# Down-projection weight forms, one pair of row blocks per four attention steps instead of five, through three raw buffers instead of two, the raw weights centred by GpSimd instead of ScalarE

### What is the reference?

```python
# x: (8, 2048, 2048) f32, one sequence per core
xn = layernorm(x) * ln_scale + ln_bias
Q, K, V = (proj(W) for W in (Wq, Wk, Wv))        # 16 heads of 128, 16 global tokens in front
attn = softmax(Q K^T / sqrt(128) + mask)         # band of 256 keys plus the global tokens
x = layernorm(x + (attn V) Wo^T + x)
W = (wq - 128.0) * scale[:, None]                # for gate, up and down; wq is int32 in 0..255
h = silu(x Wg^T) * (x Wu^T)                      # 5632 hidden columns
x = layernorm(x + h Wd^T)
```

### Which lines change?

The centring of an item moves from ScalarE to GpSimd, behind the issue of the next item's load. The items are spaced by four steps instead of five, so that they lie in steps 10 to 185 instead of 10 to 229. `WR` has a third buffer, at an address that the input stage has left by then, and a load waits for the store of the item three before it instead of two. The amount of work in an item is unchanged.

```diff
@@ -262,7 +262,7 @@
     XQ = [[sb("XQ%d%d" % (kh, tc), 56 + 8 * kh + 16 * tc, 4096, BF16) for tc in range(2)] for kh in range(2)]
     XS = {1: sb("XS1", 88, 4096, BF16), 6: sb("XS6", 96, 4096, BF16), 7: sb("XS7", 104, 4096, BF16)}
     XST = [sb("XST%d" % i, (88, 92, 200, 116)[i], D, BF16) for i in range(4)]
-    WR = [sb("WR%d" % i, 160 + 4 * i, 2048, BF16) for i in range(2)]
+    WR = [sb("WR%d" % i, (160, 164, 196)[i], 2048, BF16) for i in range(3)]
     WX = [sb("WX%d" % i, 184 + 3 * i, 1536, BF16) for i in range(2)]
 
     HA = sb("HA", 148, 16 * 1024, BF16)
@@ -828,10 +827,8 @@
 
     def v_item(v, n, o):
 
-        r, x = WR[n % 2], WX[n % 2]
+        r, x = WR[n % 3], WX[n % 2]
         q = [r[:, j * 512:(j + 1) * 512] for j in range(4)]
-        if o == 0:
-            return
         if o == 1:
             v.wait_ge(S["wi_centred"].h, S["wi_centred"].of(n))
             if n >= 2:
@@ -1230,8 +1227,8 @@
             past = s - (END_AT[("o", 7, 3)] + 9)
             if 0 <= past < 8 and past % 2 == 0:
                 v_token_form(v, 0, XF_ORDER[0][past // 2])
-            if ITEM0 <= s < ITEM0 + 5 * NITEM:
-                v_item(v, (s - ITEM0) // 5, (s - ITEM0) % 5)
+            if ITEM0 <= s < ITEM0 + 4 * NITEM:
+                v_item(v, (s - ITEM0) // 4, 1 + (s - ITEM0) % 4)
             if s == N_O - 2:
                 v_centre_gu(v, 0)
             if s == N_O - 1:
@@ -1296,8 +1293,6 @@
                     a.wait_ge(sc_done.h, sc_done.of(i - 3))
                 ex_done.inc(a.activation(P[i % 3][:, lo:272], bank[:, 144 + lo:416], AF.Exp,
                                          bias=nmax[i % 4][:, :], accum_out=rsum[i % 4][:, :]), i)
-            if ITEM0 <= s < ITEM0 + 5 * NITEM and (s - ITEM0) % 5 == 0:
-                s_item_centre(a, (s - ITEM0) // 5)
             for tt in range(NT):
                 end = END_AT[("o", tt, 3)]
                 if s == end + 3:
@@ -1338,14 +1333,6 @@
                     a.wait_ge(S["v2_st%d" % (8 + ti)].h, S["v2_st%d" % (8 + ti)].of(0))
                 o3c_done.inc(a.activation(acc(p, ep, 2, ti), B[SETS[(7 * ep + 1) % 2][ti]][:, :], AF.Copy),
                              (p, ep, ti))
-
-    def s_item_centre(a, n):
-        s = S["wr_ld%d" % (n % 2)]
-        a.wait_ge(s.h, s.of(n))
-        if n == 0:
-            a.wait_ge(init.h, init.of("zp"))
-        r = WR[n % 2]
-        S["wi_centred"].inc(a.activation(r[:, :], r[:, :], AF.Identity, bias=nzp[:, :]), n)
 
     def s_n2(a, tt):
         a.wait_ge(r2_done.h, r2_done.of(tt))
@@ -1431,10 +1418,18 @@
 
         if n < 2:
             g.wait_ge(nm_done.h, nm_done.of(NT - 1))
+        elif n == 2:
+            g.wait_ge(tr_done.h, tr_done.of(31))
         else:
-            s = S["wr_st%d" % (n % 2)]
-            g.wait_ge(s.h, s.of(n - 2))
-        S["wr_ld%d" % (n % 2)].inc(g.dma_start(out=WR[n % 2][:, :], in_=wd_in[n // 22, n % 22]), n, 16)
+            s = S["wr_st%d" % (n % 3)]
+            g.wait_ge(s.h, s.of(n - 3))
+        S["wr_ld%d" % (n % 3)].inc(g.dma_start(out=WR[n % 3][:, :], in_=wd_in[n // 22, n % 22]), n, 16)
+
+    def g_item_centre(g, n):
+        s = S["wr_ld%d" % (n % 3)]
+        g.wait_ge(s.h, s.of(n))
+        r = WR[n % 3]
+        S["wi_centred"].inc(g.tensor_scalar(r[:, :], r[:, :], -ZP, None, ALU.add), n)
 
     def g_u(g, p, ep, ti):
 
@@ -1514,8 +1508,12 @@
             if h + 2 <= 15:
                 g_wqk(g, h + 2)
             for n in range(NITEM):
-                if (5 * n + 6) // 16 == h:
+                if (4 * n + 1) // 16 == h:
                     g_item(g, n)
+                    if n >= 1:
+                        g_item_centre(g, n - 1)
+                    if n == NITEM - 1:
+                        g_item_centre(g, n)
             if h == 2:
                 g.wait_ge(nm_done.h, nm_done.of(NT - 1))
                 S["wo_ld3"].inc(g.dma_start(out=WO[3][:, :], in_=wo_in[3]), 3, 16)
@@ -1528,8 +1526,8 @@
             if h == 14:
                 g.wait_ge(chain.h, chain.of(("k", 14, 3)))
                 g.wait_ge(chain.h, chain.of(("kg", 14)))
-                for i in range(2):
-                    g.wait_ge(S["wr_st%d" % i].h, S["wr_st%d" % i].of(NITEM - 2 + i))
+                for n in range(NITEM - 3, NITEM):
+                    g.wait_ge(S["wr_st%d" % (n % 3)].h, S["wr_st%d" % (n % 3)].of(n))
                 S["wo_ld2"].inc(g.dma_start(out=WO[2][:, :], in_=wo_in[2]), 2, 16)
         for tt in range(NT):
             if tt == 9:
@@ -1636,8 +1634,8 @@
         S["wx_st%d" % (n % 2)].inc(s.dma_start(out=dst[4:7, :, cols].rearrange("f p k -> p f k"),
                                                in_=WX[n % 2][:, :].rearrange("p (f k) -> p f k", f=3)), n, 16)
         s.wait_ge(wi_done.h, wi_done.of((n, 4)))
-        S["wr_st%d" % (n % 2)].inc(s.dma_start(out=dst[0:4, :, cols].rearrange("f p k -> p f k"),
-                                               in_=WR[n % 2][:, :].rearrange("p (f k) -> p f k", f=4)), n, 16)
+        S["wr_st%d" % (n % 3)].inc(s.dma_start(out=dst[0:4, :, cols].rearrange("f p k -> p f k"),
+                                               in_=WR[n % 3][:, :].rearrange("p (f k) -> p f k", f=4)), n, 16)
 
     def sp_wf(s, p, m):
 
@@ -1671,7 +1669,7 @@
         for tt in range(2, NT):
             sp_x(s, tt)
         for step in range(8, 4 * 60 + 8):
-            n, r = divmod(step - ITEM0 - 5, 5)
+            n, r = divmod(step - ITEM0 - 4, 4)
             if r == 0 and 0 <= n < NITEM:
                 sp_item(s, n)
             gr, r = divmod(step - 8, 4)
@@ -1706,8 +1704,8 @@
         sp_x2(s, NT - 1)
         for i in range(4):
             s.wait_ge(S["x2_st%d" % i].h, S["x2_st%d" % i].of((12, 9, 15, 14)[i]))
-        for i in range(2):
-            s.wait_ge(S["wr_st%d" % i].h, S["wr_st%d" % i].of(NITEM - 2 + i))
+        for n in range(NITEM - 3, NITEM):
+            s.wait_ge(S["wr_st%d" % (n % 3)].h, S["wr_st%d" % (n % 3)].of(n))
         for m in range(84):
             sp_wf(s, 0, m)
             if m == 7:
```

More of the change, by code:

```diff
@@ L302, in build_nc @@
     mhalf = small("mhalf", 1, F32)
-    nzp = small("nzp", 1, F32)
     nmax = [small("nmax%d" % i, 1, F32) for i in range(4)]
@@ L1496, in pool @@
         init.inc(g.memset(mhalf[:, :], -0.5), "mhalf")
-        init.inc(g.memset(nzp[:, :], -ZP), "zp")
         g.memset(PG[0][:, :], 0.0)
```

### Where does the old version spend its time?

One profiled execution on the slowest core, in us unless ns is written; L12 is line 12 of the kernel. 1 busy time (PEld: TensorE's weight loads), 2 busy tenths in 40 slices (PEclk: granted clock), 3 DMA queues, 4 the chain that ended last, 5 costly groups with the idle time before them and its releaser, 6 DMA issues.

```text
span 2853.4 us, 44260 instructions; the slowest of 8 cores (2831.1 to 2853.4 us)
## 1 busy us (share of the span) xinstructions
PE 2696.1 (94%) x13553; PEld 1264.5 (44%) x13553; DVE 1738.5 (61%) x3418; ACT 701.7 (25%) x1254; POOL 291.6 (10%) x441
## 2 busy tenths in 40 slices
PE   2799999999997899999999999999899999999995
PEld 1445445445443344444444444444344444444442
DVE  4547666666666656566666663446567666752937
ACT  2324444444443221222222221000122222210001
POOL 1100000000000001100000000213100000001524
PEclk9899999999999999999999999999999999999998
DMA  7345665465466355654444445767855665555755
GB/s 185 114 69 126 147 144 133 114 142 129 113 137 163 131 177 182 206 96 89 89 87 85 86 95 173 203 161 174 150 115 116 134 131 119 119 140 150 212 165 198
DMA packets 128287, 392.17 MB, mean 137 GB/s; under 512 B 10304, under 2 KB 65472, under 8 KB 105024
## 3 DMA queue, kind: packets, MB, share of 16 engines
q0 software_dynamic: 29776, 166.21, 33.1%
q1 hardware_dynamic: 98288, 223.14, 23.7%
HBM read 444.36 MB, written 94.37 MB: 189 GB/s over the span
## 4 chain that ended last, share of the span: by engine, by line
PE 84%; DVE 5%; DMA 5%; issue 3%; ACT 2%; POOL 1%; DVEq 0%; ACTq 0%; POOLq 0%; SPq 0%
PE bank L509 37%; PE bank L654 16%; PE bank L412 11%; PE bank L444 8%; PE bank L425 7%; DMA XB<-x 2%; DMA wfsp<-WR 2%; PE bank L544 1%; PE bank L583 1%; DMA WGU<-wgu 1%; DMA WR<-wd 1%; DVE bst L722 1%; ACT P L1297 1%; PE bank L389 1%; DVE nmax L1047 1%
## 5 line engine op out<-in xcount | busy, mean ns | idle before, releaser
L509 PE MATMUL bank<-XS,WS 128*128 128x512 bf16 x2112 | 498.6, 379 | 1.8 <-ACT SVC L1372 1.8
L412 PE MATMUL bank<-xnT,WQK 128*128 128x512 bf16 x2048 | 476.8, 382 | 7.3 <-DVE xnT L799 7.3
L654 PE MATMUL bank<-WF,HF 128*128 128x512 bf16 x1584 | 344.0, 379 | 2.7 <-DVE HF L1073 2.7
L509 PE MATMUL bank<-XQ,WS 128*128 128x512 bf16 x1408 | 335.8, 382 | 8.1 <-DVE WS L869 4.8
L509 PE MATMUL bank<-XQ,WGU 128*128 128x512 bf16 x1408 | 333.6, 380 | 0.0
L509 PEld LDWEIGHTS bank<-XS,WS 128*128 128x128 bf16 x2112 | 206.4, 98 | 251.6 <-issue 3.8
L412 PEld LDWEIGHTS bank<-xnT,WQK 128*128 128x128 bf16 x2048 | 199.3, 98 | 222.9 <-issue 14.8
L869 DVE TENSOR_TENSOR WS<-WGU 128x1024 bf16<-128x1024 bf16 x440 | 288.4, 689 | 0.2 <-DVE WGU L827 0.2
L911 DVE TENSOR_TENSOR TC<-bank,SVC 128x512 f32<-128x512 f32 x88 | 60.9, 692 | 322.4 <-ACT SVC L1372 322.4
L654 PEld LDWEIGHTS bank<-WF,HF 128*128 128x128 bf16 x1584 | 154.4, 98 | 191.3 <-issue 6.3
L425 PE MATMUL bank<-WV,xnT 128*128 128x512 bf16 x1024 | 238.4, 384 | 0.0
(11 more groups left out here) (134 smaller groups left out, 2906.5 us busy)
## 6 DMA issues: line engine op xcount, KB each, us to landing
WGU<-wgu POOLq DMA_DIRECT2D x88, 1024.0 KB, 9.3
WF<-wfsp SPq DMA_DIRECT2D x140, 512.0 KB, 4.3
WR<-wd POOLq DMA_DIRECT2D x44, 512.0 KB, 5.5
wfsp<-WR SPq DMA_DIRECT2D x44, 512.0 KB, 3.3
wfsp<-WX SPq DMA_DIRECT2D x44, 384.0 KB, 3.7
XB<-x SPq DMA_DIRECT2D x16, 1024.0 KB, 6.2
WQK<-wqk POOLq DMA_DIRECT2D x16, 1024.0 KB, 12.4
XO<-x SPq DMA_DIRECT2D x16, 1024.0 KB, 5.0
```

What stands on the lines that cost most here:

```text
L412: ins = t.matmul(bank[:, :], w, xnT[:, m * T + b * 512:m * T + (b + 1) * 512], start=start, stop=stop)
L509: ins = t.matmul(bank[:, :], w[:, m * 128:(m + 1) * 128], xv[:, :, m * 128:(m + 1) * 128], start=fresh and m == 0, stop=m == 7, skip_group ...
L654: ins = t.matmul(B[banks[ti]][:, :], h_form(p, ep, k, gg, jj, ti), WF[p][kib][:, j * 512:(j + 1) * 512], start=fresh and gg == 0 and jj == ...
```

### How fast was the old version?

| | before |
|---|---|
| time, median of 3 runs | 2858.09 us (2855.44 to 2860.22) |
| the profiled execution's time | 2854.89 us |
| its span on the slowest core (core 7) | 2853.4 us |
| spans of the 8 cores | 2831.1 to 2853.4 us |
| mean granted TensorE clock of the cores | 0.984 to 0.987 |
| TensorE busy | 2696.1 us (94%) |
| VectorE busy | 1738.5 us (61%) |
| ScalarE busy | 701.7 us (25%) |
| GpSimd busy | 291.6 us (10%) |
| chain that ended last: TensorE's share | 84% |

### What was expected?

TensorE was taken to bound the kernel, through its idle time in the attention and the clock lost around it. Gains of 14 us (holes) and 11 us (heads 12 to 14), less 3, made 22 us: 2836 us, between 2822 and 2852.

### Did it help?

Run time went up by 6.0%.

| | before | changed |
|---|---|---|
| time, median | 2858.09 us | 3029.59 us (3026.66 to 3032.45, 4 runs) |
| ratio to before, 95% interval | | 1.0601 (1.0582 to 1.0619) |
| span of the profiled execution, slowest core | 2853.4 us | 3026.4 us |
| spans of the 8 cores | 2831.1 to 2853.4 us | 2989.9 to 3026.4 us |
| mean granted clock of the cores | 0.984 to 0.987 | 0.967 to 0.973 |

The changed kernel is 6.0% slower, about 171 us, on every core. Executions in which one die ran at a lower clock are left out of all ratios here.

A forecast was written before the change was run, and what follows sets the result against it.

The forecast's parts named there:

- What binds the kernel, and where: Whole kernel: TensorE bounds it, so only its idle time in the attention counts, and the clock lost around it.
- The duration of a pass: GpSimd's centring of an item's 2048 elements: at most 5.5 us, within the 14 us or so of four steps.
- I take 3 us for both: Heads 0 to 11: 3 us lost to GpSimd delaying VectorE and to the first item being wanted a step earlier.
- 8 us of clock: Attention: clock regained as TensorE's idle time goes, 5.4 us around two holes, some 2.5 us in heads 12 to 14.
- The two holes at the starts of heads: Heads 0 to 11: TensorE's holes of 4.35 and 4.45 us both go with three buffers, 14 us with their clock.
- The gain in heads 12 to 14: Items leave heads 12 to 14: 8.6 us less TensorE idle time and some 2.5 us of clock, about 11 us.
- The way to the other side: Heads 0 to 11: late or slowing GpSimd passes stall TensorE 1 us per item, giving 2880 us; chance of slower 0.06.

### Why was the prediction wrong?

**The cause of the result.** GpSimd's pass over `WR`, in place on bf16 in SBUF, keeps most kinds of VectorE's operations on SBUF data out until it ends or is about to. A scaling of the softmax's probabilities (into `Pn`), 0.29 us long alone, took 5.58 us and ended 0.08 us after the pass that it met; VectorE was busy 180 us more for the same 3418 instructions. This stands in the softmax chain of which TensorE waits for the end. With the centring alone given back to ScalarE, the time was 2843.73 us instead of 3029.59: the move to GpSimd costs 186 us, 4.2 us for each of the 44 items. With 44 such passes added to the kernel before, over data that nothing reads, the time rose by 5.15%, 147 us. A second cause is part of the 186: the pass stood in GpSimd's list behind the issue of the next load, and with these two lines swapped the changed kernel took 2956.78 us, 73 less.

The Trainium skill, SBUF — State Buffer, section "Who interferes with whom", has this rule: VectorE's second pair of SBUF ports is GpSimd's only one, it is locked for a whole instruction, and scalings in a two-port mode and operations with two SBUF inputs contend for it. By that rule the trace agrees in what is held, the scalings of the probabilities (`Pn`, and `PG` for the global tokens) and the item's additions and subtractions, and in what is not: in the changed kernel's attention the 10 maxima over PSUM and the 23 reciprocals that lie wholly under a pass took no longer than elsewhere, at most 0.44 and 0.16 us. Three operations on PSUM data did take longer, 1.4 to 2.0 us instead of 0.3 to 0.7, and each has its recorded start while a held `PG` ahead of it had not ended. The run with the pass cut into four agrees too: it lost 1.53% instead of 6.01%, and no `Pn` took over 1.9 us. That it is these ports was not tested otherwise; what the runs show is the hold, its length, and which operations it meets.

**What binds the kernel, and where: right.** The prediction said that only TensorE's idle time in the attention counts and the clock lost around it. The whole loss lies there (831 us became 1002, the rest went from 1840 to 1842), as 110 us of idle time and 61 us of slower matmuls.

**The duration of a pass: right.** At most 5.5 us was estimated for an operation without a row; it took 5.38.

**The step that failed: "It may still delay VectorE somewhat ... I take 3 us for both".** VectorE was taken to have room because it is busy 63 to 68% in heads 0 to 11, and GpSimd because a pass fits in the 14 us of four steps. Both shares are true, and neither prices an operation in the middle of a dependent chain that stands for 5 us. TensorE's list runs only two steps ahead of the softmax, and a stop of this length goes through to it: TensorE waited 122 us for VectorE's results in the softmax, 111.8 of them in 38 waits for its last operation on the probabilities, where before it waited 32 us. The term was 3 us and measured 186, with the late passes in it; where no weights hung on them, the 44 passes alone cost 147.

**The clock, counted for the gain and not for the loss.** The prediction credited 8 us of clock to idle time that would go, but put none beside its risk. After a wait of 3.60 us the granted clock was 0.56 for 3 us. With passes cut into four, where TensorE had four waits over 3 us and not fifteen, the matmuls took 8 or 9 us more, not 61.

**The two holes at the starts of heads: wrong in the changed kernel, half right without GpSimd.** The third buffer was to close both holes in TensorE's work, 14 us with their clock. With the centring on ScalarE they shrink, from 4.1 and 4.6 us of waiting to 1.95 and 2.09, but stay: VectorE then waits for a store out of `WX`, the buffers of the new forms, of which there are still two. On GpSimd they grew: VectorE waited 24.1 us in two waits, TensorE up to 15.2 us at once. The prediction counted the steps from a load's issue to its use, and not that in GpSimd's list the centring of item n - 1 stood behind the issue of item n's load, which waits for a store; and at the start of a head that store lands late (GpSimd stood 24.4 us there, from 448 us on), while 6 MB of other weights are being read. The load of item n - 1 had long landed: its pass began right behind the issue. With the two lines swapped these waits vanished and the kernel took 2956.78 us, ratio 1.0343.

**The gain in heads 12 to 14: the sign right, half the size.** There TensorE has less work per step, and taking the items out was to bring its idle time down to the rate of a stretch of 19 us without items, 2.1 us idle. That was too short a sample. With the centring on ScalarE and the items gone, TensorE idles 15.6 of 116 us, 13%, not 11%: 5.0 us less than before, not 8.6. And it is not the lighter load of VectorE that gives them: before, one wait there was 6.07 us long, behind centred weights that came late, and the rest of the idle time is about the same. The whole gain of the schedule is about 14 us (0.48%, interval 0.30 to 0.65), against 25 in the prediction's sum ahead of its 3 for the risks.

**The way to the other side: named, mis-sized.** "GpSimd's passes come late or slow VectorE so much that it stalls TensorE" is what happened, by both halves. It was priced at 1 us an item where 4.2 were measured, and given a chance of 0.06.

### What carries over to other kernels?

Work moved to an idle GpSimd isn't free while VectorE works on SBUF data (shown here for passes that read and write SBUF): look for the operations of VectorE under it that have SBUF inputs, and ask which of them stands in a chain that the bound engine waits for. Each pass costs up to its own length there, whatever share of time either engine is busy, and again in the clock that follows TensorE's wait. If it must be GpSimd, short instructions hold less (four pieces instead of one: 44 us lost, not 171, where 35 us of TensorE's waits were for passes that came late), and in its in-order list nothing that is ready should stand behind an issue that waits for a store.

### What was not expected of the hardware?

- The Trainium skill, SBUF — State Buffer, section "Who interferes with whom", has it that whoever issues first gets the ports. Operations of VectorE whose recorded start lay up to 0.43 us before that of the pass were still held to its end: a scaling recorded at 514.50 us was held by a pass recorded at 514.62. So by that rule "first" in the profile isn't first at the ports. The Trainium skill, Perfetto Trace Analysis, section "GPSIMD Engine Instruction", warns that a GpSimd instruction's span in a profile is unreliable, which fits but does not prove it.
- Of the 19 held additions and subtractions 17 came free 1.44 us before the recorded end of the pass (one that began at 497.49 us and took 3.78 ended at 501.27, the pass at 502.71); scalings as a rule ended 0.08 us after it.
- GpSimd's passes never lengthened: 5354 to 5535 ns over all 44, with VectorE at work on both sides of each.
- The pass took 5.38 us for 2048 bf16 elements, 2.6 ns each, and 1.49 us for 512, 2.9 ns each: a fourfold cut costs GpSimd itself only 10%.
